# A fused vision-and-text network on one core: the slice stage as one pipeline over chunks, and a combined transpose-and-transform in the Fourier layers

## The chip, the cores and the metric

The kernel runs on one core of one Trainium2 chip. The metric is the device time of one execution in microseconds (us). TensorE is called PE here (PEld is its loading of the stationary operand), VectorE DVE, ScalarE ACT, GpSimd POOL, SyncE SP. A matmul names its stationary operand first (K rows by M columns are loaded), then streams N columns of the moving operand. A float32 matmul appears in the profile as two instructions; a transpose through PE appears as one.

## The reference

Eight samples of 576 tokens (64 from a Fourier neural operator over an image, 512 given as text) with 64 features pass five stages, each normed and added to the residual `h`. What the change touches is the first and the third:

```python
# first: four Fourier layers, then two 1x1 convolutions
x_ft = rfft2(x); lo/hi = einsum(x_ft[corner 12x12], w); back = irfft2(out_ft)   # per layer
...
# third: slice attention, per sample and head (8 heads, 64 slices g, 64 features)
fx_mid = x @ W_fx + b_fx;  x_mid = x @ W_x + b_x
slice_weights = softmax((x_mid @ W_slice + b_slice) / temp)          # over g
slice_token = einsum('bhnc,bhng->bhgc', fx_mid, slice_weights)
slice_token = slice_token / (slice_weights.sum(n) + 1e-5)
q, k, v = slice_token @ W_q, slice_token @ W_k, slice_token @ W_v
attn = softmax(q k^T * 64**-0.5);  out_slice = attn @ v
out_x = einsum('bhgc,bhng->bhnc', out_slice, slice_weights)
h = h + out_x(heads joined) @ W_out + b_out
# fourth and fifth: multi-query attention on layernorm(h), mixture of experts on layernorm(h)
```

## The kernel before

`early_fusion_kernel` runs stages one after the other, each in a `Block` of its own, at whose end all engines meet: `fno_stage` (Fourier layers), `load_tokens`, `norm_stage` 0, `l1_stage` (the long one), `fanin_norm_stage`, `slice_stage`, `norm_stage` 1, `mqa_stage`, `norm_stage` 2, `moe_stage`, `store_tokens`. Inside a block the order of each engine is the order in which the code is written, and waits are on semaphores. There is no planner.

**Fourier layers.** Each of four layers is a list of named steps (`fno_steps`), and each step fills PSUM banks of a ring of six; a bank is emptied by DVE or ACT in turn ("va"), and PE waits for the bank six fills back. From L518 on a layer does: `inv_y` (16 fills of two matmuls with N 256, L522), then `turn_r` (16 fills of four transposes of `relu_u`, L537), each followed, two fills later, by `project` (four small matmuls, L528), then `fwd_y` (8 fills of eight matmuls with `relu_u` stationary and `fy` moving, N 48, L550), `turn_x` (L557), `fwd_x` (L563), `mix2` (L569). The last layer stops after `project`.

**Slice stage.** The tokens of a sample lie in five chunks of 128, 128, 128, 128 and 64 rows. DVE, ACT and PE run a loop of four iterations (`Fori`), two samples each. In an iteration PE makes logits for ten chunks (L1825), DVE subtracts the maxima (L1726, L1728), ACT exponentiates (L1785), DVE sums, inverts and multiplies (L1734, L1736, L1738), PE transposes the weights (L1832), pools with N 65 (L1839), transposes the pooled tokens (L1845), applies `W_fx` (L1850), `W_q`, `W_k`, and `W_v W_out` (L1853, L1855, L1859), the scores (L1864), transposes (L1870), multiplies (L1876) and makes the output with N 64 (L1883); DVE adds it to `res` (L1770). Each step is done for both samples before the next, so the loop walks through its steps as phases. The weights of the stage are loaded at its start (L1682), after which DVE and PE prepare `wxs` and `wvo`. `norm_stage` 1 then norms all of `res` and PE transposes it into `xt`, which `mqa_stage` reads.

## Time and profile before

| | us |
|---|---|
| median of 3 runs (6929.83 to 6943.42) | 6937.0 |
| the profiled execution | 6939.7 |
| its span | 6938.0 |
| Fourier layers, 0 to 397.8 | 397.8 |
| slice stage, 5503.5 to 5887.1 | 383.6 |
| norm stage 1, 5887.1 to 5912.8 | 25.7 |

The sections of the page say: PE is busy for 6540.4 us (94%) of the span, DVE 81%, ACT 75%. The mean granted clock of PE was 0.943 of full speed. A busy PE isn't a PE at its peak; the granted clock of a stretch (PEclk, 1.00 is 2.4 GHz and 0.50 is 1.2 GHz) says how fast it was. Lines are those of the program above.

### The profile page before, as it was taken

The numbers are of one execution on the slowest core, as the hardware profiler recorded it, in microseconds if no ns is written. First come the engines' busy times: TensorE is split into PE (matmuls) and PEld (weight loads), VectorE is DVE, ScalarE is ACT, GpSimd is POOL, SyncE is SP. The second block draws the span as 40 slices with busy tenths as digits, with TensorE's granted clock in tenths as the row PEclk, the third lists the DMA queues.
The fourth block names the chain that finished last, engine by engine and source line by source line (L and its number), as shares of the span: only waits on it lengthen the run. The fifth ranks groups of instructions, "written<-read, shape, count | busy, mean of one in ns | idle before, by whom it ended". The sixth has DMA issues, their size and how long they took to land. (4 is left out here: it accounts for less than half of the span.)

```text
span 6938.0 us, 216847 instructions
## 1 busy us (share of the span) xinstructions
PE 6540.4 (94%) x88694; PEld 4444.5 (64%) x88694; DVE 5630.6 (81%) x7379; ACT 5173.0 (75%) x4420; POOL 342.0 (5%) x383
## 2 busy tenths in 40 slices
PE   8869999999999999999999999999999687899978
PEld 6746666666666666666666666666666466465546
DVE  3259999999999999999999999999999644455545
ACT  2149998998999899899989998998999311455531
POOL 0011111000000000000000000001000000000000
PEclk8789999999999999999999999999999755899978
DMA  2011110110111011011101110110111000000000
GB/s 64 29 32 36 41 38 25 38 41 25 35 41 38 25 36 43 27 33 40 39 23 36 42 34 27 39 40 25 37 40 36 5 0 0 17 22 21 28 32 7
DMA packets 111399, 215.08 MB, mean 31 GB/s; under 512 B 20163, under 2 KB 32942, under 8 KB 109937
## 3 DMA queue, kind: packets, MB, share of 16 engines
q1 hardware_dynamic: 106606, 188.48, 9.0%
q8 instruction: 736, 12.06, 0.7%
q0 software_dynamic: 576, 9.44, 0.4%
q10 hardware_dynamic: 3278, 3.44, 0.2%
q14 instruction: 203, 1.66, 0.1%
HBM read 175.24 MB, written 21.36 MB: 28 GB/s over the span
## 5 line engine op out<-in xcount | busy, mean ns | idle before, releaser
L1361 PE MATMUL l_score<-l_unit,l_sel 128*32 128x288 f32 x67584 | 4301.2, 408 | 64.2 <-DVE l_unit L1077 37.8
L1208 ACT ACTIVATE l_unit<-l_q,l_xdup 128x2304 f32<-128x2304 f32 x1920 | 4118.1, 2208 | 109.6 <-PE l_score L1361 73.8
L1361 PEld LDWEIGHTS l_score<-l_unit,l_sel 128*32 128x32 f32 x67584 | 2804.2, 109 | 1413.0 <-issue 340.7
L1077 DVE TENSOR_SCALAR l_unit<-l_q,l_xdup 128x2304 f32<-128x2304 f32 x2304 | 3229.7, 1409 | 63.6 <-PE l_score L1361 61.2
L1119 DVE SCALAR_TENSOR_TENSOR l_wide_acc<-l_row,l_minus_k,l_wide_acc 128x576 f32<-128x576 f32 x1512 | 1217.0, 808 | 0.0
L2062 DVE TENSOR_REDUCE mq_mx<-mq_wide 128x1 f32<-128x576 f32 (+1 forms) x320 | 240.4, 751 | 238.8 <-PE mq_wide L2231 238.7
L941 POOL TENSOR_TENSOR l_vbs<-l_vb,l_bvb 128x64 f32<-128x64 f32 x288 | 212.1, 737 | 3654.8 <-PE l_score L1385 3516.2
L1232 ACT ACTIVATE l_e<-l_e,l_vb 128x576 f32<-128x576 f32 x288 | 222.9, 774 | 181.3 <-DVE l_e L1130 166.1
L2152 ACT ACTIVATE mq_p<-mq_wide,mq_nmx 128x576 f32<-128x576 f32 (+1 forms) x320 | 234.0, 736 | 118.6 <-DVE mq_nmx L2064 118.6
L1240 ACT COPY l_at<-l_turn 128x512 f32<-128x512 f32 x288 | 166.8, 579 | 163.6 <-PE l_score L1385 142.4
L1377 PE MATMUL l_acc<-l_e,l_vbs 128*32 128x256 f32 (+1 forms) x2304 | 212.5, 407 | 2.8 <-DVE l_e L1153 2.8
L1160 DVE COPY l_at<-l_score 64x128 f32<-64x128 f32 x288 | 80.0, 278 | 161.4 <-PE l_score L1385 143.0
L2217 PE MATMUL mq_wide<-mq_keys,mq_q 64*128 64x384 f32 (+5 forms) x960 | 199.0, 486 | 12.1 <-DVE mq_last_vals L2054 3.9
L1385 PEld LDWEIGHTS l_turn<-ident,l_e 128*128 128x128 f32 x1152 | 121.2, 141 | 134.2 <-issue 134.2
L1130 DVE TENSOR_TENSOR l_e<-l_score,l_minus_qsum 128x576 f32<-128x576 f32 x264 | 195.8, 742 | 3.2 <-PE l_score L1361 3.2
L1385 PE MATMUL l_turn<-ident,l_e 128*128 128x128 f32 x1152 | 189.7, 287 | 0.0
L2245 PE MATMUL mq_turned<-ident,mq_p 128*128 128x128 f32 (+1 forms) x1280 | 182.3, 269 | 3.7 <-DVE mq_c_out L2088 0.9
L2217 PEld LDWEIGHTS mq_wide<-mq_keys,mq_q 64*128 64x128 f32 (+1 forms) x960 | 96.2, 176 | 128.1 <-issue 41.2
L1401 PEld LDWEIGHTS l_score<-l_at,l_vf 128*64 128x64 f32 x3840 | 162.3, 138 | 23.1 <-issue 23.1
L1401 PE MATMUL l_score<-l_at,l_vf 128*64 128x96 f32 x3840 | 171.3, 249 | 0.8 <-ACT l_at L1240 0.8
L2245 PEld LDWEIGHTS mq_turned<-ident,mq_p 128*128 128x128 f32 (+1 forms) x1280 | 133.7, 141 | 35.1 <-issue 31.3
L2142 ACT COPY mq_pt<-mq_turned 128x128 f32<-128x128 f32 (+1 forms) x160 | 40.9, 255 | 154.0 <-PE mq_turned L2250 154.0
(351 smaller groups left out, 4555.4 us busy)
## 6 DMA issues: line engine op xcount, KB each, us to landing
l_row<-q_scratch SPq DMA_DIRECT2D x512, 288.0 KB
q_scratch<-l_signed_q SPq DMA_DIRECT2D x72, 144.0 KB, 4.1
fno_w_modes<-in_f_modes POOLq DMA_DIRECT2D x4, 2304.0 KB, 9.4
mq_cr<-ctx_scratch SPq DMA_DIRECT2D x8, 1152.0 KB, 5.4
ctx_scratch<-mq_c_out SPq DMA_DIRECT2D x8, 1024.0 KB, 4.3
fno_lhs<-fno_spec SPq DMA_DIRECT2D x32, 72.0 KB, 2.2
fno_lhs<-fno_spec ACTq DMA_DIRECT2D x32, 72.0 KB, 2.3
ctx_scratch<-mq_c_out SPq DMA_DIRECT2D x8, 128.0 KB, 4.3
```

Source lines behind the costliest of these rows:

```text
L1077: nc.vector.tensor_scalar(unit[:, (KEYS * p + g) % RING, :, :].rearrange("p a t -> p (a t)"), q[:].rearrange("p a t -> p (a t)"), xdup[:, ...
L1119: nc.vector.scalar_tensor_tensor(out=wide[:, a, :], in0=row[:, w % ROWS_AHEAD, :], scalar=kt[:, a, w:w + 1], in1=wide[:, a, :], op0=ALU.ma ...
L1208: nc.scalar.activation(unit[:, (KEYS * p + g) % RING, :, :].rearrange("p a t -> p (a t)"), q[:].rearrange("p a t -> p (a t)"), ACT.Relu, b ...
L1232: nc.scalar.activation(e[:, k, :], e[:, k, :], ACT.Exp, bias=vb[:, t, S:S + 1], scale=-SCALE, accum_out=z[:, k:k + 1]).then_inc(s_e, 1)
L1361: last = mm(score[32 * j:32 * j + 32, 2 * (p % 3) + half, 0:288], sel[:, j, 15 - g:47 - g], unit[:, (KEYS * p + g) % RING, j, 288 * half:2 ...
L1377: mm(acc[p0 + f:p0 + f + 32, 0:t1 - t0], vbs[:, k, f:f + 32], e[:, k, t0:t1], start=(t == 0), stop=False, tile_position=(0, p0 + f), skip_ ...
L1385: last = nc.tensor.transpose(out, e[:, k, 128 * c:128 * c + rows], ident[:])
L1401: last = mm(score[64 * h:64 * h + 64, bank, 0:KEYS * BODY], vf[:, c, 128 * hp + 64 * h:128 * hp + 64 * h + 64], at[:, :, c, rows:rows + 16 ...
L2062: nc.vector.tensor_reduce(mx[0:r, i:i + 1], wide[0:r, x:x + T], AX, ALU.max).then_inc(s_mx, 1)
L2152: nc.scalar.activation(p[0:r, n % 3, T * h:T * h + T], wide[0:r, x:x + T], ACT.Exp, bias=nmx[0:r, i:i + 1], scale=SCALE, accum_out=z[0:r, ...
L2217: mm(wide[0:r, x:y], q[half, k, hp, t0:t1], keys[half, k, x - x0[h]:y - x0[h]], start=True, stop=True, tile_position=(64 * h, 0))
L2245: i = turn(out[:, 128 * j:128 * j + r], p[0:r, m % 3, x:x + 128], ident[0:r, 0:r])
```

## The change

Three things change.

1. **Fourier layers.** `turn_r` and `fwd_y` become one step, `both`: 32 fills of two matmuls with `relu_u` stationary and `turn_fy` (the identity and `fy` side by side, N 176) moving. Each fill is emptied by two copies of one engine, into `r_t` and `g_y`. `g_y` is kept in another order, so `turn_x` reads its stationary operand with a step of 12 elements. `fwd_x` and `mix2` make six fills of 2/3 the size where they made four. In the last layer `inv_y` takes the tokens as stationary and `by` as moving, so that its result lies turned already; `turn_r` is gone there.

2. **Slice stage.** The loop over pairs of samples becomes one unrolled sequence of 54 slots `s`. In slot `s` DVE centres chunk `s` and divides chunk `s - 1`; PE makes the logits of chunk `s` and transposes and pools chunk `s - 2`. The steps that come once a sample `b` stand in the slots `5b + 7 + r` with r from 0 to 5, those that come once a pair `P` of samples in the slots `10P + 18 + q` with q from 0 to 5 (the output, the residual, the norm that was `norm_stage` 1, and the transposes into `xt`). Pooling takes `xn` (now 128 wide, its upper 64 columns all ones) as stationary and the weights as moving (N 512), so one matmul a chunk gives the pooled features of all heads in rows 0 to 63 and the normalizer 64 times over in rows 64 to 127. `W_q W_k^T` and `W_fx` are multiplied together ahead of the pipeline (`wqk`), likewise `W_fx W_v W_out` (`wvo`). The output takes the weights as moving (N 288).

3. **Around it.** The weights of the slice stage are loaded by SP during `fanin_norm_stage`; the ring of banks has six members, and two more banks hold the pools. POOL writes ones into 64 columns of `xn` instead of one at the start of `fanin_norm_stage`. `norm_stage` 1 is now the one ahead of `moe_stage`.

```diff
 fno_steps():
-    steps = [... ("inv_y", 16), ("turn_r", 16), ("fwd_y", 8), ("turn_x", 6), ("fwd_x", 4), ("mix2", 4)]
+    steps = [... ("inv_y", 16), ("both", 32), ("turn_x", 6), ("fwd_x", 6), ("mix2", 6)]
...
-            for k, src in mine("turn_r", 16):
-                move(r_t[:, k % 8, :], src).then_inc(done, 1)
...
+            for x, src in mine("both", 32):
+                new = src[:, 0:352].rearrange("p (g n) -> p g n", g=2)
+                move(r_t[:, x // 2 % 8, 256 * (x % 2):256 * (x % 2) + 256].rearrange("p (g n) -> p g n", g=2), new[:, :, 0:128])
+                move(g_y[:, :, x, :], new[:, :, 128:176]).then_inc(done, 1)
...
+                        if last:
+                            i = mm(out[:, at], t_y[:, k, 128 * j:128 * j + 128], by[:].rearrange("p j n -> p (j n)"), start=True, stop=True)
...
+                if not last:
+                    for x in range(32):
+                        emptied(pe, l, FIRST["inv_y"] + x // 2)
+                        out = fill("both", x)
+                        for g in range(2):
+                            i = mm(out[:, 176 * g:176 * g + 176], relu_u[:, x, 128 * g:128 * g + 128], turn_fy[:], start=True, stop=True)
+                        i.then_inc(s_full, 1)
+                        if x % 2 and x >= 5:
+                            project(x // 2 - 2)
...
 slice_stage, DVE:
+            def slices(b):
+                k = b % 2
+                v.wait_ge(s_pool, 5 * b + 5)
+                nc.vector.tensor_scalar(norm[S:128, :], pool_bank[S:128, k, :], 1e-5, None, ALU.add).then_inc(s_norm, 1)
+                v.wait_ge(s_norm, b + 1)
+                nc.vector.reciprocal(rnorm[S:128, :], norm[S:128, :]).then_inc(s_rnorm, 1)
+                v.wait_ge(s_rnorm, b + 1)
+                nc.vector.tensor_copy(rnorm[0:S, :], rnorm[S:128, :]).then_inc(s_moved, 1)
...
+                nc.vector.tensor_tensor(pt[:, k, :], pool_bank[:, k, :], rnorm[:], ALU.mult).then_inc(s_pt, 1)
...
+            for s in range(END):
+                if s < CHUNKS:
+                    centre(s)
+                for b, r in at(s):
+                    if r == 0:
+                        slices(b)
+                    if r == 2:
+                        att_centre(b)
+                    if r == 3:
+                        att_divide(b)
+                for P, q in pair_at(s):
+                    if q == 1:
+                        added(P)
+                    if q == 2:
+                        variance(P)
+                    if q == 3:
+                        normed(P)
+                if 0 <= s - 1 < CHUNKS:
+                    divide(s - 1)
...
 slice_stage, PE, slot s:
+                    mm(fill("logit", s)[0:r, :], xt[:, b, 128 * c:128 * c + r], wxs[:], start=True, stop=True).then_inc(s_full, 1)
...
+                    if r == 1:
+                        pe.wait_ge(s_pt, b + 1)
+                        out = fill("u", b)
...
+                    if q == 0:
+                        pe.wait_ge(*emptied(("ow", 2 * P + 1)))
+                        pe.wait_ge(*emptied(("turn_w", 10 * P + 9)))
+                        for x in range(2):
+                            out = fill("out", P, x)
+                            for hp in range(4):
+                                for k in range(2):
+                                    i = mm(out[64 * k:64 * k + 64, 0:H], ow[:, k, 64 * hp:64 * hp + 64], wt[:, P % 2, k, hp, H * x:H * x + H],
+                                           start=(hp == 0), stop=(hp == 3), tile_position=(0, 64 * k), skip_group_check=True)
...
+                    pe.wait_ge(s_prob, m + 1)
+                    out = fill("turn_w", m)
...
+                    mm(pool_bank[:, b % 2, :], xn[0:r, m, :], w[0:r, m % W, :], start=(c == 0), stop=(c == 4)).then_inc(s_pool, 1)
...
 fanin_norm_stage:
-            nc.gpsimd.memset(xn[:, :, S:S + 1], 1.0).then_inc(s_one, 1)
+            nc.gpsimd.memset(xn[:, :, S:128], 1.0).then_inc(s_one, 1)
+            for t, a in sw.loads:
+                sp.dma_start(t, a).then_inc(sw.loaded, 16)
```

On PE, from the last rounds of `turn_r` into `fwd_y` of a Fourier layer, before (`fno_bank` is the ring, `fno_mid` the bank of `project`; x4 is four matmuls in a row):

```order
L225 REGISTER_ALU
L528 MATMUL fno_mid<-fno_r_t,fno_proj 32x128 x4
L537 MATMUL fno_bank<-fno_ident,fno_relu_u 128x128 x4
L225 REGISTER_ALU
L528 MATMUL fno_mid<-fno_r_t,fno_proj 32x128 x4
L225 REGISTER_ALU
L528 MATMUL fno_mid<-fno_r_t,fno_proj 32x128 x4
L225 REGISTER_ALU
L528 MATMUL fno_mid<-fno_r_t,fno_proj 32x128 x4
L550 MATMUL fno_bank<-fno_fy,fno_relu_u 128x48 x48
```

And the same place after the change:

```order
L530 MATMUL fno_mid<-fno_r_t,fno_proj 32x128 x4
L551 MATMUL fno_bank<-fno_turn_fy,fno_relu_u 128x176 x4
L228 REGISTER_ALU x2
L530 MATMUL fno_mid<-fno_r_t,fno_proj 32x128 x4
L551 MATMUL fno_bank<-fno_turn_fy,fno_relu_u 128x176 x4
L228 REGISTER_ALU x2
L530 MATMUL fno_mid<-fno_r_t,fno_proj 32x128 x4
L228 REGISTER_ALU x2
L530 MATMUL fno_mid<-fno_r_t,fno_proj 32x128 x4
L228 REGISTER_ALU x2
L530 MATMUL fno_mid<-fno_r_t,fno_proj 32x128 x4
L565 MATMUL fno_bank<-fno_turn_fy,fno_t_x 128x128 x24
```

Between two rounds of `project` there stand four transposes (one instruction each) before, and four matmuls of N 176 (two instructions each) after; the 64 matmuls of N 48 that followed are gone.

On PE in the slice stage, before, from the last pooling matmuls of an iteration (`sl_w` the weights, `sl_pt`, `sl_tok`, `sl_att_t` tiles of the sample steps, `sl_ow` the projected attention):

```order
L1839 MATMUL sl_bank<-xn,sl_w 128x65 x16
L583 REGISTER_ALU x2
L1845 MATMUL sl_bank<-ident,sl_pooled 65x128 x4
L583 REGISTER_ALU x2
L1845 MATMUL sl_bank<-ident,sl_pooled 65x128 x4
L583 REGISTER_ALU
L1850 MATMUL sl_bank<-sl_pt,sl_wfx 64x64 x8
L583 REGISTER_ALU
L1850 MATMUL sl_bank<-sl_pt,sl_wfx 64x64 x8
L583 REGISTER_ALU x2
L1853 MATMUL sl_bank<-sl_tok,sl_wq 64x512
```

After the change, the slots 18 and 19, of which slot 18 holds the output of the first pair (L2003):

```order
L1960 MATMUL sl_bank<-sl_wxs,xt 128x512
L1969 MATMUL sl_bank<-sl_pt,sl_wqk 65x64 x8
L1973 MATMUL sl_bank<-sl_wvo,sl_pt 64x64 x8
L2003 MATMUL sl_bank<-sl_wt,sl_ow 64x288 x16
L2028 MATMUL sl_bank<-ident,sl_w 128x128 x4
L2032 MATMUL sl_pool<-sl_w,xn 128x512
L1960 MATMUL sl_bank<-sl_wxs,xt 64x512
L1979 MATMUL sl_bank<-sl_pt,sl_us 64x64 x8
L2011 MATMUL sl_bank<-ident,sl_z 128x128 x4
L2013 MATMUL sl_bank<-ident,sl_z 64x128
L2028 MATMUL sl_bank<-ident,sl_w 128x128 x4
L2032 MATMUL sl_pool<-sl_w,xn 128x512
```

What stood in phases over ten chunks (pooling, sample steps, output) now stands between the logits (L1960) and the transposes (L2028) of single chunks.

On DVE, after the change, slot 7 with the normalizer of the first sample, and the start of slot 8 (`sl_norm` is 64 rows of 512; before, the normalizer was 128 rows of 4, L1745):

```order
L1762 TENSOR_REDUCE sl_mx<-sl_bank 128x8
L1766 TENSOR_TENSOR sl_w<-sl_bank,sl_mx 128x512
L1781 TENSOR_SCALAR sl_norm<-sl_pool 64x512
L1783 RECIPROCAL sl_rnorm<-sl_norm 64x512
L1785 COPY sl_rnorm<-sl_rnorm 64x512
L1789 TENSOR_TENSOR sl_pt<-sl_pool,sl_rnorm 128x512
L1772 TENSOR_REDUCE sl_sm<-sl_w 128x8
L1774 RECIPROCAL sl_rs<-sl_sm 128x8
L1776 TENSOR_TENSOR sl_w<-sl_w,sl_rs 128x512
L1762 TENSOR_REDUCE sl_mx<-sl_bank 128x8
L1766 TENSOR_TENSOR sl_w<-sl_bank,sl_mx 128x512
```

The four rows L1781 to L1789 stand between the centring of chunk 7 and the division of chunk 6.

## Rows read from the trace of the kernel before

**Rows 1.** Windows by stage: stretch, its length, busy time of each engine, PEclk, DMA.
```profile
5503.50:5887.10 383.60, 306.76 (x1538) 233.76 (x1538) 167.54 (x319) 75.64 (x124) 1.56 (x3) 0.59 0.01 2
5887.10:5912.80 25.70, 9.95 (x40) 5.27 (x40) 17.38 (x28) 7.49 (x13) 4.21 (x3) 0.50 0.00 0
```

**Rows 2.** Waits in the slice loop: who waited for whom, total, times, longest.
```profile
DVE sl_nrm L1743 <- PE sl_bank L1839: 81.2, 8, 11.1
DVE res L1770 <- PE sl_bank L1883: 61.0, 8, 7.7
```

**Rows 3.** Timeline of PE, second slice iteration: start, length, line, form, count.
```profile
5628.39 1.09 PE L1832 MATMUL sl_bank<-ident,sl_w 128*128 128x128 f32 x4 [6.55 <-DVE sl_w L1738]
...
5665.17 3.68 PE L1850 MATMUL sl_bank<-sl_pt,sl_wfx 65*64 65x64 f32 x32
5668.64 3.59 PE L1853 MATMUL sl_bank<-sl_tok,sl_wq 128*64 128x512 f32 x4
...
5683.77 1.97 PE L1876 MATMUL sl_bank<-sl_vo,sl_att_t 64*64 64x64 f32 x32
5685.67 16.20 PE L1883 MATMUL sl_bank<-sl_ow,sl_wt 128*128 128x64 f32 x80
```

**Rows 4.** Windows inside the second slice iteration.
```profile
5613.00:5622.00 9.00, 8.84 (x19) 2.96 (x17) 8.61 (x14) 3.78 (x6) 0.00 (x0) 0.94 0.00 0
...
5628.00:5643.00 15.00, 9.98 (x41) 6.76 (x41) 13.40 (x28) 5.06 (x9) 0.00 (x0) 0.50 0.00 0
5643.00:5663.00 20.00, 20.00 (x81) 18.16 (x80) 0.77 (x3) 0.37 (x1) 0.00 (x0) 0.50 0.00 0
```

**Rows 5.** Groups by form, slice stage: busy us, mean ns, idle before.
```profile
L1728 DVE TENSOR_TENSOR sl_w<-sl_bank,sl_mx 128x512 f32<-128x512 f32 x32 | 22.1, 691 | 1.1
...
L1726 DVE TENSOR_REDUCE sl_mx<-sl_bank 128x8 f32<-128x512 f32 x32 | 21.8, 681 | 7.6 <-PE sl_bank L1825 7.6
...
L1785 ACT ACTIVATE sl_w<-sl_w 128x512 f32<-128x512 f32 x32 | 20.1, 629 | 99.9 <-DVE sl_w L1728 99.9
...
L1736 DVE RECIPROCAL sl_rs<-sl_sm 128x8 f32<-128x8 f32 x32 | 6.5, 203 | 1.1
```

**Rows 6.** Groups by form, fan-in stage.
```profile
L1470 DVE RECIPROCAL fan_gate<-fan_den 128x576 f32<-128x576 f32 x4 | 15.0, 3753 | 0.1
...
L1481 DVE TENSOR_REDUCE fan_total<-res 128x10 f32<-128x640 f32 x4 | 3.3, 820 | 0.1
```

**Rows 7.** Timeline of the fan-in stage, two runs of L1554.
```profile
5442.33 2.19 PE L1554 MATMUL fan_o<-o_key_t,fan_fold 128*64 128x288 f32 x8 [4.77 <-DMA fan_bias<-in_l_fanb]
...
5462.57 1.19 PE L1554 MATMUL fan_o<-o_key_t,fan_fold 128*64 128x288 f32 x8 [2.90 <-DVE fan_y L1474]
```

**Rows 8.** Timeline of PE, third Fourier layer.
```profile
245.76 5.62 PE L507 MATMUL fno_bank<-fno_bx,fno_v_in 128*128 128x128 f32 x48 [0.74 <-ACT fno_v_in L303]
...
255.88 13.98 PE L522 MATMUL fno_bank<-fno_t_y,fno_by 96*128 96x256 f32 x64
...
272.04 0.43 PE L528 MATMUL fno_mid<-fno_r_t,fno_proj 128*32 128x128 f32 x8
272.40 0.66 PE L537 MATMUL fno_bank<-fno_ident,fno_relu_u 128*128 128x128 f32 x4
272.98 0.43 PE L528 MATMUL fno_mid<-fno_r_t,fno_proj 128*32 128x128 f32 x8
...
284.45 23.20 PE L550 MATMUL fno_bank<-fno_fy,fno_relu_u 128*128 128x48 f32 x128
```

**Rows 9.** Windows in the same layer.
```profile
284.00:287.00 3.00, 2.91 (x31) 2.71 (x31) 0.53 (x1) 0.04 (x1) 0.00 (x0) 1.00 0.02 5
...
290.00:307.00 17.00, 17.00 (x81) 17.00 (x81) 1.67 (x3) 0.98 (x2) 0.00 (x0) 0.50 0.00 0
```

**Rows 10.** Timeline of PE after L550 in the third layer.
```profile
308.30 5.18 PE L557 MATMUL fno_bank<-fno_ident,fno_t_x 128*128 128x128 f32 x24 [0.65 <-ACT fno_t_x L303]
```

**Rows 11.** Timeline of PE, first logit matmul of the slice loop.
```profile
5518.48 2.05 PE L1825 MATMUL sl_bank<-sl_wxs,sl_xs 128*128 128x512 f32 x2 [4.46 <-DVE sl_xs L1714]
```

More of the change, by code:

```diff
@@ L160, in fno_steps @@
 def fno_steps():
-    steps = [("proj", 1), ("modes", 3), ("mix1", 6), ("inv_x", 6), ("turn_y", 8), ("inv_y", 16), ("turn_r", 16),
-             ("fwd_y", 8), ("turn_x", 6), ("fwd_x", 4), ("mix2", 4)]
+    steps = [("proj", 1), ("modes", 3), ("mix1", 6), ("inv_x", 6), ("turn_y", 8), ("inv_y", 16), ("both", 32),
+             ("turn_x", 6), ("fwd_x", 6), ("mix2", 6)]
     first, owners = {}, []
@@ L458, in _ @@
             pe.wait_ge(s_pv, 11)
-            for k in range(4):
-                mm(bank[:, 2 + k, 0:288], lift[:, k // 2, :], img_x[:, 288 * (k % 2):288 * (k % 2) + 288], start=True, stop=True).then_inc(s_pre, 1)
+            for k in range(6):
+                mm(bank[:, (2 + k) % 6, 0:192], lift[:, k // 3, :], img_x[:, 192 * (k % 3):192 * (k % 3) + 192], start=True, stop=True).then_inc(s_pre, 1)
             for h in range(2):
@@ L516, in layer @@
                     i.then_inc(s_full, 1)
[L518 to L525 removed]
+                def project(k):
+                    if last:
+                        emptied(pe, l, FIRST["inv_y"] + k)
+                    else:
+                        for x in (2 * k, 2 * k + 1):
+                            emptied(pe, l, FIRST["both"] + x)
                     at = 128 * (k // 2 % 4)
@@ L544, in layer @@
                     return
-                for k in range(8):
-                    out = fill("fwd_y", k)
-                    for j in range(8):
-                        g, xh = k // 4, 8 * (k % 4) + j
-                        i = mm(out[:, 48 * j:48 * j + 48], relu_u[:, xh, 128 * g:128 * g + 128], fy[:], start=True, stop=True)
-                    i.then_inc(s_full, 1)
-                step_in_sbuf(pe, l, "fwd_y", 8)
+                step_in_sbuf(pe, l, "both", 32)
                 for k in range(6):
@@ L1654, in slice_stage @@
-        ow = pair("ow", [128, 256])
-        bank = ctx.enter_context(nc.psum_tensor("sl_bank", [128, ring.size, 512], F32))
-        s_w = sem("weights"); s_zero = sem("padding"); s_pre = sem("pre_pe"); s_pv = sem("pre_v"); s_xs = sem("xs"); s_full = sem("full")
+        rtemp = sb("rtemp", [65, 8]); wxs = sb("wxs", [128, 512]); vo_w = sb("vo_w", [S, 512]); a_w = sb("a_w", [S, S]); g_w = sb("g_w", [S, 520])
+        wqk = sb("wqk", [65, 520]); wvo = sb("wvo", [65, 512]); eps = sb("eps", [128, 1])
@@ L1661, in slice_stage, with emptied @@
+        s_tot = sem("total"); s_mean = sem("mean"); s_cen = sem("centred"); s_sq = sem("squares"); s_var = sem("var"); s_std = sem("std")
+        s_rstd = sem("rstd"); s_xn = sem("xn")
         emptied_sem = {"v": s_ev, "a": s_ea}
-        NW = 16 * (9 + 1)
-        def emptied(eng, n, *fills):
-            for who, count in ring.latest(fills):
-                wait_apart(eng, (s_w, NW), emptied_sem[who], n * ring.per[who] + count)
+        def emptied(fill):
+            n = f_at[fill]
+            return emptied_sem[owner[n]], owner[:n + 1].count(owner[n])
@@ L1669, in heads, with bank_of, full @@
+        def bank_of(fill):
+            return bank[:, f_at[fill] % RING, :]
+        def full(fill):
+            return s_full, f_at[fill] + 1
         def heads(ap):
             return ap.rearrange("p (h g) -> p h g", h=8)
[L1672 to L1677 removed]
@@ L1679, in _, with chunk, rows, by_chunk @@
-        @block.sync
-        def _(sp):
-            for t, name in loads:
-                sp.dma_start(t[:], d[name]).then_inc(s_w, 16)
-            sp.dma_start(bslice[S:S + 1, :], d["s_bslice"]).then_inc(s_w, 16)
+        def chunk(s):
+            b, c = divmod(s, 5)
+            return b, c, min(T, 128 * c + 128) - 128 * c
+        def rows(P):
+            return slice(10 * P, 10 * P + 10)
+        def by_chunk(a):
+            return a.rearrange("p (k c) f -> p c k f", k=2)
+        block = ctx.enter_context(nc.Block())
@@ L1878, in _ @@
-                for k in range(2):
-                    out = fill("out", k, reads=["ow"])
-                    for c in range(5):
-                        r = rows_of(c)
-                        for hp in range(4):
-                            i = mm(out[0:r, 64 * c:64 * c + 64], wt[k][:, hp, 128 * c:128 * c + r], ow[k][:, 64 * hp:64 * hp + 64],
-                                   start=(hp == 0), stop=(hp == 3))
-                    i.then_inc(s_full, 1)
+                    if c == 0 and b >= 2:
+                        pe.wait_ge(s_pt, b - 1)
```

557 lines of the change are left out of this document (315 added, 242 removed).

## The prediction

> **What bounds the kernel now.** I read the windows by stage first, then the waits, the timeline of one slice iteration and of one Fourier layer, and last the groups by form, for prices. The change touches the slice stage, the norm behind it and the Fourier layers; the long stage between them, the query attention and the experts run the same instructions. The slice stage takes 383.6 us and the norm 25.7 [rows 1], 409.3 together. In the slice stage PE is busy for 306.8 us, but at a mean granted clock of 0.59, and DVE for 167.5. The reader is to see phases there, not one bound: DVE waits 81.2 us for the pooling and 61.0 for the output [rows 2], and both phases run at 0.50, 1.2 GHz, although PE is busy without a gap [rows 4]. They stream few columns for each load of 128: the output takes 16.2 us for 80 instructions of N 64 [rows 3]. Where the logits stream N 512, the clock is 0.94 and 19 instructions take 8.84 us, 0.47 each [rows 4]. In a Fourier layer the same happens to L550 (N 48): 23.2 us [rows 8], after a start at 1.00 then 0.50 [rows 9].
>
> **Fourier layers.** From the end of L522 (255.88 + 13.98 = 269.86) to the end of L550 (284.45 + 23.20 = 307.65) are 37.8 us. A project is 0.36 us (272.04 to 272.40), four transposes 0.58 (272.40 to 272.98) [rows 8]. After: 32 fills of two matmuls with N 176, four instructions. At the full clock an instruction costs 5.62/48 = 0.117 us with N 128 and 13.98/64 = 0.218 with N 256 [rows 8], so 0.155 with N 176, and 32 x 4 x 0.155 + 16 x 0.36 = 25.6 us. That is 12.2 less in each of three layers. DVE and ACT must empty a fill each per 1.6 us, two copies of 0.7 at most together (0.69 for 512 elements, rows 5), so they stay hidden. With nothing that streams 48 columns ahead of it, turn_x starts at the full clock: 24 transposes at 0.145 instead of 5.18 us [rows 10], 1.7 less, three times. The last layer loses the transposes: the 0.58 of each of 16 rounds, 9.3 us, and the start of that step. Sum: 36.6 + 5.1 + 9.3 = 51 us. Bounds: if the clock fell to 0.50 in the new step, its instructions would double to 0.31, 39.7 + 5.8 = 45.5 us, a loss of 7.7 a layer, and 9.3 - 23 = -14 in all (a loss). On the other side fwd_x could stay warm for longer, 2 us a layer: 57. I take 51, since N 128 and N 256 of the same step list run at 1.00.
>
> The Trainium skill (TensorE: Matmul & The Clock Gate, Part 3) says that a load of the stationary operand overlaps running matmuls only if they use other row groups, and these matmuls use all rows. The trace disagrees here: 0.218 for N 256 and 0.117 for N 128 leave 0.016 us beside the columns [rows 8], where a load alone holds L550 at 2.91/31 = 0.094 [rows 9]. It is a rival below.
>
> **Slice stage, work on DVE.** A chunk costs 0.68 + 0.69 + 0.68 + 0.20 + 0.69 = 2.94 us (the reduction, the subtraction, the second reduction taken like the first, the inverse, the product) [rows 5], 40 of them 117.6. What is new and dear is the normalizer: L1783 inverts 64 rows of 512 elements where L1745 had four elements. A reciprocal took 3.753 us for 576 elements [rows 6] and 0.203 for 8 [rows 5], 6.25 ns an element, so 3.35 for 512. With the addition (0.68), the copy to the lower rows (not in the trace; 0.4 if it runs like the cheapest, 0.69 like the dearest pass over 512, I take 0.4) and the product (0.69) it makes 5.1 a sample. The attention softmax adds 1.36 + 1.55. So 8.0 a sample, 64.2 in all. A pair adds its residual and norm: passes of 0.82 over 640 elements [rows 6], four of them, and smaller ones, 4.6; 18.5. DVE: 200.3 us, more than the 167.5 + 17.4 of before.
>
> **Work on PE.** Per chunk four instructions of N 512 (logits, pooling) and four transposes. At the full clock 4 x 0.45 + 0.58 = 2.4 us; at half 4 x 0.90 (3.59 us for four) + 1.09 = 4.7 [rows 3]. Per sample: u and vo, 32 instructions, 3.7 [rows 3], I take 2.1 at the full clock; scores, transposes, ow 1.0 each (L1876: 1.97 for two samples). Per pair the output: 32 instructions of N 288 in two column groups, 1.19/8 to 2.19/8 each [rows 7], 4.8 or 8.8; transposes 2.3 or 3.9. Per pair of samples (ten slots) PE needs 41 us warm and 73 cold, DVE 50.1. ACT has some forty steps at 0.63 or less [rows 5], 25 at most: hidden. So DVE bounds a warm pipeline and PE a cold one.
>
> **Where DVE waits.** The matmuls of u wait for sl_pt; behind them in PE's queue stand vo, the output in slot 18 + 10P, the transposes, the pooling and then the logits of the next slot, for which DVE waits. From sl_pt on DVE has a division and one slot, 1.6 + 2.9 = 4.5 us. PE has 2.1 + 4.8 + 1.5 + 0.9 = 9.3 warm in the output slot: a wait of 4.8; before that PE idles for over 3 us under the reciprocal, so I expect it cold for the first part, 3 us more: 8. In the slots 8, 13, 23, 33 without output: 2.1 + 0.8 + 1.5 + 0.9 = 5.3, a wait of 0.8 warm, 5 cold; I take 3. Until chunk 39 is centred three output slots (18, 28, 38) and four others pass: 24 + 12 = 36 us. Semaphore steps 0.1 a slot: 4. DVE's work until then is 200.3 less 16 that comes later: 184. Together 224.
>
> **Start and end.** The weights are there already. PE then does three runs of 16 small instructions (0.115 each), 1.8 + 0.2 + 1.8 for the wider ones and waits 1.2 for ACT's copies: 10.5, with the block's start and the first logits 12.8; before, the first logits started 15.0 us into the stage [rows 11]. After chunk 39 comes a chain without company: division and the rest 3.9, last transposes and pooling 2.0, DVE 12.7 (5.1 + 1.4 + 1.6 + 2.8 + 0.8 + 1.0), PE cold 3.7 + 3 x 1.0 + 8.8 + 1.4 + 2.8 = 19.7, ACT eight steps at 0.63 or less [rows 5], 4.5, and hand-overs 1: 44 us. Stage: 12.8 + 224 + 44 = 281, against 409.3: 128 us less. The wider memset on POOL (2560 elements instead of 40) runs while the fan-in stage waits 4.77 us for its weights [rows 7], so I put it at nothing; uncovered, about 2.
>
> **Sum.** 51 + 128 = 179 less than the profiled 6939.7: 6761; the profiled execution lies 2.7 above the median, so 6758. Bounds of the slice part: all warm, waits 3 x 4.8 + 4 x 0.8 = 18, stage 261, 148 less. All cold: 73 instead of 50 for ten slots, 331, 78 less.
>
> **Rivals.**
> - *Cold pipeline.* PE idles under each reciprocal and drops to 1.2 GHz in every sample. For it: transposes at 66% busy stay at 0.50 [rows 4]. Against: once cold, PE is the bound, is never idle, and 512-column streams brought 0.94. Time: 6939.7 - 51 - 78 - 3 = 6808.
> - *Warm pipeline.* The idle stretches don't drop the clock. Time: 6939.7 - 51 - 148 - 3 = 6738.
> - *Loads don't overlap.* An instruction of N 176 costs 0.094 + 0.155 = 0.249: 32 x 4 x 0.249 + 5.8 = 37.7 us, so nothing is won in three layers. Against: L522 and L507. Time: 51 - 37 = 14 and 128, 6939.7 - 142 - 3 = 6795. By that rule of the Trainium skill (TensorE: Matmul & The Clock Gate, Part 3) this is the outcome.
> - *Lockstep, slower.* The chain of one chunk (logits 1.8, centring 1.4, exponential 0.6, division 1.6, transposes 1.1, copy 0.6, pooling 1.8 = 8.9 us) isn't overlapped, because the ring of six or the five buffers of weights hold PE back. 40 x 8.9 = 356, plus 17 a sample and 17 a pair, 204, plus start and end 57: 617, 208 more than before; less 51, 7094. It turns to slower when DVE's waits up to chunk 39 pass 409 + 51 - 13 - 44 - 184 = 219 us, where I have 40. Against it: two fills a slot, so the bank of logits s was freed by the centring of s - 3.
>
> **Numbers.** The measurement tells about 0.2% (14 us) from no change. Forecast, mixed clock, 0.5; warm 0.17; cold 0.2; no overlap 0.09; lockstep 0.03; the rest 0.01. The range holds the forecast, the warm case and most of the cold one: 6725 to 6822. Faster by over 0.2%: 0.96; within: 0.01; slower: 0.03.
>
> **What would show it.** The profile after: L1783 eight times at about 3.35 us; L551 at 0.155 us an instruction and a clock of 1.00; DVE busy for about 200 us in a slice stage of 281, with waits of 5 to 10 us for L1960 behind each L2003; a granted clock of 0.7 to 0.9 there. I am wrong if the clock stays at 0.50, if DVE waits in slots without an output or L1969, or if the wide reciprocal is cheaper.

## The result, and the profile after

The changed kernel takes 6747.7 us (median of 4 runs, 6745.23 to 6749.18) against 6936.1: a ratio of 0.9728 with an interval of 0.9711 to 0.9745. The prediction was 6758, range 6725 to 6822. Its profiled execution has a span of 6747.5 us, 190.5 less than the 6938.0 of before. Cut at the first instruction on POOL of each block, that is:

| Stretch | Before, us | After, us | Difference | Forecast |
|---|---|---|---|---|
| Fourier layers (from the start) | 397.8 | 352.4 | -45.4 | -51 |
| Norm and long stage | 5040.4 | 5036.8 | -3.6 | 0 |
| Fan-in | 65.5 | 65.4 | -0.1 | 0 |
| Slice stage (before: with norm) | 409.2 | 275.9 | -133.3 | -128 |
| Query attention, norm, experts | 1025.1 | 1017.0 | -8.1 | 0 |

In the windows of the slice stage the stretch is first the whole stage, then DVE's first centring to chunk 39's, then what follows it; two short ones after that hold the wait under an inverse and the slot behind it, and the last three PE's work behind another inverse (sample 2), up to the end of the first pair's output. The columns are the length, the busy time of PE, PEld, DVE, ACT and POOL, and the granted clock.

```profile
5454.60:5730.50 275.90, 210.74 (x1140) 122.76 (x1140) 195.35 (x309) 89.27 (x165) 0.61 (x2) 0.77 0.00 1
5467.10:5681.10 214.00, 170.31 (x911) 97.16 (x911) 170.31 (x269) 69.38 (x130) 0.00 (x0) 0.82 0.00 1
5681.10:5730.50 49.40, 28.60 (x173) 17.63 (x171) 22.62 (x36) 16.17 (x29) 0.00 (x0) 0.64 0.00 0
5574.00:5579.00 5.00, 1.03 (x3) 0.19 (x1) 4.90 (x4) 1.92 (x5) 0.00 (x0) 0.95 0.00 0
5579.00:5588.00 9.00, 8.72 (x44) 5.81 (x45) 4.49 (x9) 2.94 (x6) 0.00 (x0) 0.50 0.00 0
...
5546.30:5547.40 1.10, 1.01 (x16) 1.01 (x16) 1.03 (x4) 0.00 (x0) 0.00 (x0) 1.00 0.00 0
5547.40:5549.00 1.60, 1.60 (x20) 1.53 (x20) 1.56 (x3) 0.00 (x0) 0.00 (x0) 0.60 0.00 0
5549.00:5552.00 3.00, 3.00 (x20) 2.50 (x20) 1.71 (x4) 1.58 (x3) 0.00 (x0) 0.64 0.00 0
5552.00:5555.00 3.00, 3.00 (x24) 2.14 (x20) 0.00 (x0) 1.24 (x3) 0.00 (x0) 1.00 0.00 0
```

[Rows 1] had the old stage at a clock of 0.59 with DVE busy for 44% of it. Here DVE is busy for 170.3 of 214.0 us, and the clock is 0.82; in the tail it is 0.64. The fourth and fifth rows show how the clock falls: PE is busy for 1.03 of 5 us, and then runs at 0.50 for the whole next slot. In the last four PE has waited less, starts at 1.00, and has a mean clock of 0.60 and 0.64 over the next 4.6 us before it is at 1.00 again.

The waits in the stage (who waited for whom, total, times, longest) and, by form, the inverse and the copy behind it (busy, mean ns, idle before):

```profile
DVE sl_mx L1762 <- PE sl_bank L1960: 46.2, 13, 8.3
...
PE sl_bank L1969 <- DVE sl_pt L1789: 24.8, 8, 4.2
...
DVE res L1813 <- PE sl_bank L2011: 11.7, 1, 11.7
```

```profile
L1783 DVE RECIPROCAL sl_rnorm<-sl_norm 64x512 f32<-64x512 f32 x8 | 26.8, 3349 | 0.3
...
L1785 DVE COPY sl_rnorm<-sl_rnorm 64x512 f32<-64x512 f32 x8 | 3.4, 422 | 0.3
```

The 81.2 and 61.0 us of [rows 2] are gone. Of the 46.2, 8.3 are the stage's start, which leaves 37.9. The timeline of PE after, a Fourier layer and two samples (start, length, line, form, count):

```profile
246.09 3.74 PE L551 MATMUL fno_bank<-fno_turn_fy,fno_relu_u 128*128 128x176 f32 x24
249.77 0.42 PE L530 MATMUL fno_mid<-fno_r_t,fno_proj 128*32 128x128 f32 x8
250.12 1.46 PE L551 MATMUL fno_bank<-fno_turn_fy,fno_relu_u 128*128 128x176 f32 x8
251.51 0.43 PE L530 MATMUL fno_mid<-fno_r_t,fno_proj 128*32 128x128 f32 x8
...
273.50 3.31 PE L565 MATMUL fno_bank<-fno_turn_fy,fno_t_x 128*128 128x128 f32 x24
...
5543.18 1.59 PE L1960 MATMUL sl_bank<-sl_wxs,xt 128*128 128x512 f32 x2
5546.39 1.16 PE L1969 MATMUL sl_bank<-sl_pt,sl_wqk 65*65 65x64 f32 x16 [1.61 <-DVE sl_pt L1789]
...
5549.05 5.09 PE L2003 MATMUL sl_bank<-sl_wt,sl_ow 128*64 128x288 f32 x31
...
5574.01 1.02 PE L1960 MATMUL sl_bank<-sl_wxs,xt 128*128 128x512 f32 x2
5579.28 2.02 PE L1969 MATMUL sl_bank<-sl_pt,sl_wqk 65*65 65x64 f32 x16 [4.25 <-DVE sl_pt L1789]
...
5587.12 1.84 PE L1960 MATMUL sl_bank<-sl_wxs,xt 128*64 128x512 f32 x2
```

and of DVE where it waits:

```profile
5556.62 0.68 DVE L1762 TENSOR_REDUCE sl_mx<-sl_bank 64x8 f32<-64x512 f32 x1 [5.85 <-PE sl_bank L1960]
...
5574.69 3.35 DVE L1783 RECIPROCAL sl_rnorm<-sl_norm 64x512 f32<-64x512 f32 x1
...
5578.53 0.69 DVE L1789 TENSOR_TENSOR sl_pt<-sl_pool,sl_rnorm 128x512 f32<-128x512 f32 x1
5579.14 0.68 DVE L1772 TENSOR_REDUCE sl_sm<-sl_w 128x8 f32<-128x512 f32 x1
...
5588.99 0.68 DVE L1762 TENSOR_REDUCE sl_mx<-sl_bank 64x8 f32<-64x512 f32 x1 [5.33 <-PE sl_bank L1960]
```

The reader is to see two kinds of sample. Samples are counted from 0. Ahead of sample 2 the logits take 1.59 us, PE is cold until somewhere in them, and then waits only 1.61 us for sl_pt; u takes 1.16 us at 1.00, and the output, part of it at the lower clock, 5.09 (4.10 wherever it ran at 1.00, in later runs). Ahead of sample 3 the logits take 1.02, PE is done at 5575.03, hardly behind the start of the inverse, and waits 4.25 us; u takes 2.02 and the logits at the end of the queue 1.84. DVE waits about as long behind the second, which has no output, as behind the first.

### The profile page after: what moved, and what is told of

The parts are those of the page before. It is cut to its first block and busy times, and to the rows that moved or that the text cites. A ratio compares the mean times of both kernels' runs of the same rounds, so it can differ in the third digit from the quotient of the medians.

```text
span 6747.5 us, 215105 instructions
## 1 busy us (share of the span) xinstructions
PE 6382.2 (95%) x88016; PEld 4277.6 (63%) x88016; DVE 5646.1 (84%) x7412; ACT 5179.6 (77%) x4503; POOL 334.3 (5%) x379
```

## Experiments

All stand on the changed kernel. The table gives the median of each, the length of its Fourier and its slice stage in the profile, and DVE's waits in the slice stage for the logits (without the 8.3 of the start).

| Run | Median, us | Fourier | Slice | DVE for logits |
|---|---|---|---|---|
| changed | 6747.7 | 352.4 | 275.9 | 37.9 |
| changed again | 6753.0 | 355.7 | 270.5 | 33.6 |
| slice part only | 6794.2 | 403.3 | 276.3 | 38.1 |
| logits ahead | 6746.5 | 354.3 | 268.0 | 0 |
| warm | 6736.4 | 354.0 | 255.8 | 19.8 |
| cheap inverse | 6710.7 | 350.8 | 238.4 | 23.8 |
| ahead and later | 6734.6 | 354.4 | 261.5 | 8.5 |
| the same, warm | 6738.1 | 352.0 | 260.9 | 10.2 |
| inverse on ACT | 6762.4 | 351.9 | 287.3 | 54.1 |
| projections in pairs | 6742.1 | 341.8 | 266.1 | 28.1 |
| warm, pairs, output later | 6711.3 | 341.9 | 245.3 | 8.6 |
| fours, warm tail | 6709.2 | 341.1 | 242.0 | 9.1 |
| output in two slots | 6704.4 | 337.0 | 242.3 | 9.1 |

Three things ask for caution. The slice stage of the same instructions took 275.9, 276.3, 270.5 and 266.1 us in four executions (changed, slice part only, changed again, pairs), so one profile tells nothing below some 10 us there. The difference is all in DVE's waits for the logits: without them it is 238.0, 238.2, 236.9 and 238.0. The long stage lay between 5034.6 and 5044.3. And the runs were made in several series: the kernel before took 6936.1 us beside the first result, 6935.9 beside the first four runs, 6931.3 beside the next four and 6929.9 beside the last four, while the changed kernel took 6747.7 and 6753.0. A difference of some 5 us between medians of different series is no difference, and verdicts on a few microseconds go by rows of single instructions.

### The slice part alone

```diff
-    steps = [..., ("inv_y", 16), ("both", 32), ("turn_x", 6), ("fwd_x", 6), ("mix2", 6)]
+    steps = [..., ("inv_y", 16), ("turn_r", 16), ("fwd_y", 8), ("turn_x", 6), ("fwd_x", 4), ("mix2", 4)]
     ... and all of fno_constants and fno_stage as in the kernel before
```

> The changed kernel with the Fourier layers of the kernel before (constants, step list and stage); slice stage, fan-in and behind as changed. If the parts add up as the trace shows, the Fourier stage gives its 45.4 us back and nothing else moves: 6747.7 + 45 = 6793, slice stage 276. Rival: some 12 us of the gain stand outside both changed stages (3.6 in the long stage behind the Fourier layers, 8.1 behind the slice stage); if those come from the Fourier part, 6797 to 6805.

6794.2 us (6787.5 to 6803.3): 46.5 more than the changed kernel, as the Fourier stage showed (45.4). The two parts add up. In its profile the Fourier stage took 403.3 us, 50.9 more than in the changed kernel and 5.5 more than the same instructions took before, so the 45.4 is not good to better than some 5. The 8.1 us behind the slice stage don't come from the Fourier part: that stretch took 1017.4 us here and 1017.0 in the changed kernel (1013.1 to 1021.6 in the other runs).

No run divides the 133 us of the slice stage further, between the order of the steps, the pooling with N 512 and the weights multiplied together ahead of it. The windows say only what all of it did together: clock 0.59 to 0.77, and a DVE that had waited 142 us for pooling and output.

### Is it the order of PE's queue?

```diff
 for s in range(END):
-    if s < CHUNKS:
-        b, c, r = chunk(s)
-        mm(fill("logit", s)[0:r, :], ...)
+    for t in ([0] if s == 0 else []) + ([s + 1] if s + 1 < CHUNKS else []):
+        b, c, r = chunk(t)
+        mm(fill("logit", t)[0:r, :], ...)
     ... u, vo, scores, output of slot s
```

> The logits of slot s + 1 are issued ahead of the sample's and the pair's matmuls of slot s, so that PE's queue no longer puts u, vo and the output ahead of what DVE waits for. Theory A (queue order): DVE waits 38 us for logits in twelve places behind the first; one slot of cover (2.9 us) more leaves about 2 to 3 us in each of three output slots and nothing in the others, so 25 to 30 us less: 6720. Theory B (PE is the bound whenever it is cold, so the wait only moves one slot on): less than 8 us less, 6740 to 6748, and DVE waits as long in the slot behind.

6746.5 us (6743.3 to 6753.2): nothing gained in the median, theory B's number; the stage of 268.0 us is within the spread of unaltered ones. The waits of this run, whose lines are shifted by ten (L1989 are the scores, L1970 the logits):

```profile
DVE sl_amx L1805 <- PE sl_bank L1989: 38.6, 8, 7.3
...
DVE sl_mx L1772 <- PE sl_bank L1970: 8.3, 1, 8.3
```

DVE no longer waits for logits inside the stage, and waits 38.6 us for the scores instead, in eight places, 7.1 of them in the tail. That leaves 31.5 where 37.9 had been. The wait had only changed its name: the scores stand behind the same u, vo and output. The next run gives them a slot of cover too.

```diff
-    if r == 2:
+    if r == 3:
         att_centre(b)
-    return [(P, s - 10 * P - 18) ...]
+    return [(P, s - 10 * P - 19) ...]
     ... att_divide, turn_a and ow at r + 1 too
```

> Logits one slot ahead as in the run before, and DVE takes the scores one slot later too (its two passes, the exponential, the division, the transposes, ow and the pair's steps behind them all move by one slot, so the output no longer stands in a slot with u). With the logits alone moved, DVE waited 38.6 us for the scores instead, behind the same matmuls in PE's queue. Theory A (a wait for whatever stands behind u in PE's queue; it goes when all that DVE takes has one slot of cover): waits inside the stage under 15 us, 6718 to 6728. Theory B (PE, cold under the inverse, has too much work): waits stay above 30 us wherever they are put, 6740 to 6750.

6734.6 us (6728.0 to 6739.7), 13 less than the changed kernel, of which some 5 may be the series. Neither theory's number. The waits in its stage (lines again shifted by ten):

```profile
DVE res L1823 <- PE sl_bank L2021: 26.1, 4, 11.8
PE sl_bank L1979 <- DVE sl_pt L1799: 24.4, 8, 4.1
...
DVE sl_mx L1772 <- PE sl_bank L1970: 16.8, 8, 8.3
```

Of what is in the loop 8.5 us for logits and 14.3 for the residual (26.1 without the tail's 11.8) stay. So the order of the queue is worth at most some 15 us of the 38: the stage of 261.5 is 5 below the shortest unaltered one and 15 below the longest. PE still waits 24.4 us for sl_pt.

### Is it the clock?

```diff
-    pe.wait_ge(s_pt, b + 1)
     out = fill("u", b)
+    for _ in range(3):
+        mm(out[:, :], ident[:], wxs[:], start=True, stop=True)
+    pe.wait_ge(s_pt, b + 1)
```

> Three matmuls of N 512 into the bank of u while PE waits for sl_pt, their result overwritten by u. Theory A (the idle time under the reciprocal costs the clock): u and vo fall from 4.0 to 2.1 us and what stands behind them from 5.4 to 2.9 in the five samples that run at 0.50; the samples behind an output slot, where PE waits only 1.6 us, start up to 1.2 us later. Together 10 to 16 us less: 6735. Theory B (three more matmuls only lengthen PE's queue, the clock falls all the same): 3 x 0.9 us later where PE had 4.2 us to spare, no gain, up to 5 us more: 6748 to 6753.

6736.4 us (6731.8 to 6742.5), 11 less, as theory A had it. The timeline of PE for the same sample 3 (L1968 are the added matmuls), and DVE's waits:

```profile
5569.76 2.74 PE L1968 MATMUL sl_bank<-sl_wxs,ident 128*128 128x512 f32 x6
5574.02 1.16 PE L1971 MATMUL sl_bank<-sl_pt,sl_wqk 65*65 65x64 f32 x16 [1.52 <-DVE sl_pt L1789]
...
5578.36 1.07 PE L1960 MATMUL sl_bank<-sl_wxs,xt 128*64 128x512 f32 x2
```

```profile
DVE sl_mx L1762 <- PE sl_bank L1960: 28.1, 11, 8.3
```

The added matmuls take 2.74 us of a gap of 4.25. Behind them u takes 1.16 and the logits 1.07, half of the 2.02 and 1.84 of before, and PE still has to wait 1.52 us, so they delay nothing here. In three of the eight samples (1, 5 and 7) no wait is left ahead of u. The waits for logits are 18.1 us less and the stage 20 less than in the changed kernel's profile; against the four unaltered stages the gain is 10 to 20. In all eight samples u now takes 1.11 to 1.16 us, which no unaltered execution has, and that shows the clock as the cause.

Both remedies together:

> The same with the three matmuls of N 512 ahead of u that keep the clock up. By theory A DVE is then the bound with hardly a wait until chunk 39: 12.8 + 184 + 6 + a tail of some 44, stage about 248, 28 less than 276: 6718 to 6725, little better than without them. By theory B the clock is what counts and this run is 10 us or more faster than the one without them.

6738.1 us (6735.2 to 6744.6): no better than either, and neither theory's number. The waits:

```profile
DVE res L1823 <- PE sl_bank L2023: 25.3, 4, 11.0
...
DVE sl_mx L1772 <- PE sl_bank L1970: 18.5, 7, 8.3
...
PE sl_bank L1985 <- DVE sl_w L1776: 11.5, 6, 2.4
```

DVE waits 14.3 us for the residual in the loop (25.3 less the tail's 11.0), and PE waits 11.5 us ahead of vo (L1985) for DVE's centring (L1776), six times. With the logits one slot ahead, vo falls on the bank whose logits DVE has yet to centre: the ring of six banks is now what holds PE. That reading is from these rows; no run with a larger ring was made.

### The price of the wide inverse

```diff
-    nc.vector.reciprocal(rnorm[S:128, :], norm[S:128, :])
+    nc.vector.tensor_scalar(rnorm[S:128, :], norm[S:128, :], 1.0 / 64.0, None, ALU.mult)
```

> The inverse of the normalizer (64 rows of 512 elements) is replaced by a multiplication by 1/64 (a pass like the addition ahead of it), so the slice tokens are not normalised and the output differs from the reference from there on. Theory A: 8 x (3.35 - 0.69) = 21 us off DVE, all of it on the path, and PE's idle time ahead of u falls from 4.2 to 1.6 us, which keeps it warm in more samples, 5 to 10 more: 6717 to 6727. Theory B (DVE then waits that much longer for PE, which is the bound): under 8 us, 6740 to 6748.

This kernel leaves out the normalisation of the slice tokens. 6710.7 us (6707.8 to 6714.2), 37 less: more than both theories. DVE's waits:

```profile
DVE sl_mx L1762 <- PE sl_bank L1960: 32.1, 11, 8.3
```

21 us are the eight inverses themselves. Of the other 16, 14.1 are waits for the logits (23.8 where 37.9 had been), and u took 1.11 to 1.16 us in seven of eight samples; as some 10 us of such waits also come and go between executions, the 16 are good only to that.

Then the inverse as exp(-ln(x)) on ACT:

```diff
-    nc.vector.reciprocal(rnorm[S:128, :], norm[S:128, :])
+    nc.scalar.activation(rnorm[S:128, :], norm[S:128, :], ACT.Ln)
+    nc.scalar.activation(rnorm[S:128, :], rnorm[S:128, :], ACT.Exp, scale=-1.0)
     ... on DVE the copy and the product of the normalizer stand behind the division
```

> The inverse of the normalizer as exp(-ln(x)) on ACT, which waits 128 us in the stage, in place of DVE's 3.35 us; DVE goes on with the division of the chunk before and takes the normalizer up behind it. With the inverse replaced by a cheap pass the time was 6710.7, 37 less than the changed kernel. Theory A (DVE's 3.35 us are on the path, ACT's idle time is free): two steps of 0.6 and up to two table loads of 1.28 us, of which DVE sees 1 to 2 us, 6712 to 6725. Theory B (ACT then is late with the exponential that DVE's division waits for, and with u): 2.6 us of loads a sample come back as waits, 6735 to 6745.

6762.4 us (6759.2 to 6765.0), 15 more than the changed kernel, beyond theory B. The timeline of ACT at one sample, and the waits:

```profile
5490.45 1.28 ACT L1885 ACT_TABLE_LOAD   x1
5491.75 0.63 ACT L1885 ACTIVATE sl_rnorm<-sl_norm 64x512 f32<-64x512 f32 x1
5492.39 1.28 ACT L1887 ACT_TABLE_LOAD   x1
5493.69 0.63 ACT L1887 ACTIVATE sl_rnorm<-sl_rnorm 64x512 f32<-64x512 f32 x1
```

```profile
DVE sl_mx L1762 <- PE sl_bank L1969: 62.4, 14, 9.0
...
PE sl_bank L1978 <- DVE sl_pt L1790: 26.5, 8, 4.8
...
DVE sl_rnorm L1786 <- ACT sl_rnorm L1887: 21.4, 8, 4.7
```

From 5490.45 to 5494.32 are 3.87 us, where DVE's inverse took 3.35. DVE is busy for 169.3 us in the stage, 26 less than the 195.4 of the changed kernel, and the stage is 11 longer. The sum closes: 26 less of work, 21.4 of waits for ACT's inverse, and 16 more of waits for the logits. PE waits 26.5 us for sl_pt where it waited 24.8, and is as cold as before (0.74 in the stage, 0.77 there). So taking the inverse off DVE gains nothing as long as DVE and PE both wait for it: what it costs is less its time on DVE than its time between the last pooling and u. By the Trainium skill (ScalarE: Activation LUTs, Table sets: the hidden batching unit) a logarithm and an exponential need one table load, since one set holds both. The trace has two of 1.28 us a sample (L1885, L1887): here each of the two has a load ahead of it. No run has the inverse on ACT without the second load.

### Changes of operand in the Fourier layers

```diff
-    if x % 2 and x >= 5:
-        project(x // 2 - 2)
+    if x % 4 == 3 and x >= 7:
+        project(x // 2 - 3)
+        project(x // 2 - 2)
     ... and the same in the last layer
```

> Fourier layers of the changed kernel with the projections issued two at a time. In its trace a project costs 0.36 us and the next four instructions of N 176 take 0.16 us more than their 0.153 each, and 0.19 more than 0.218 each in the last layer. Theory A (one load is not hidden at each change between 128x32 and 128x128 operands): half the changes, 7 x 0.16 x 3 + 7 x 0.19 = 4.7 us off the Fourier stage (352.4 to 347.7), 6743. Theory B (the 0.16 belongs to each project whatever stands around it): no change, 6747 to 6748.

6742.1 us (6735.2 to 6747.2). The timeline of the same layer:

```profile
240.49 4.94 PE L552 MATMUL fno_bank<-fno_turn_fy,fno_relu_u 128*128 128x176 f32 x32
245.36 0.64 PE L530 MATMUL fno_mid<-fno_r_t,fno_proj 128*32 128x128 f32 x16
245.93 2.65 PE L552 MATMUL fno_bank<-fno_turn_fy,fno_relu_u 128*128 128x176 f32 x16
...
265.34 3.31 PE L567 MATMUL fno_bank<-fno_turn_fy,fno_t_x 128*128 128x128 f32 x24
```

From the start of the step to L567 are 24.85 us, where the changed kernel has 27.41 (246.09 to 273.50). Groups of projections fell from 14 to 7: 0.37 us each. The last layer's step fell from 22.28 to 19.72 us, the same 2.56. Four times that is 10.2 us, the Fourier stage's 10.6. Theory A names the right place with half the price: I had read off 0.16 us behind a project, and the two projections now take 0.57 us together (245.36 to 245.93) where each took 0.35. What the engine does at such a change no row shows. The median shows only 5.6 of it, within the ranges of both.

### Together

```diff
     three matmuls ahead of u and projections in pairs, as above
-    return [(P, s - 10 * P - 18) ...]
+    return [(P, s - 10 * P - 20) ...]
```

> Three matmuls of N 512 ahead of u, projections two in a row, and the pair's steps (output, transposes, norm) two slots later, so that the output stands in the slot in which a sample has no matmuls. Alone, the first gave 11 us and a slice stage of 255.8, the second 10.5 us of the Fourier stage. In the first, DVE still waited 4.2 us in each of three output slots, since u, vo and the output (6.2 us of PE at the full clock) stood ahead of the logits. Theory A (spread, they fit beside DVE's work): the waits fall to about 2, stage 250, 6747.7 - 11 - 10 - 6 = 6720. Theory B (with the output two slots later the scores' or the residual's wait takes its place, as when the logits were moved): stage 256 to 260, 6726 to 6732.

6711.3 us (6708.9 to 6718.1), 36 less than the changed kernel and 42 less than it took beside this run (6753.0); a ratio of 0.9685 to before, interval 0.9672 to 0.9698. More than theory A had. The window from DVE's first centring to chunk 39's, and DVE's waits:

```profile
5459.00:5643.60 184.60, 160.38 (x921) 86.06 (x920) 170.17 (x269) 66.91 (x128) 0.00 (x0) 0.94 0.00 1
```

```profile
DVE sl_mx L1764 <- PE sl_bank L1962: 16.9, 12, 8.3
```

The clock is 0.94 instead of 0.82, 8.6 us of waits for logits are left of 37.9, and DVE, with the same 170 us of work, is busy for 92% of the stretch: it is now the bound. The output now has a slot to itself, so that nothing queues behind it and a sample's matmuls. That move was not run alone; the stage is 10.5 us shorter than with the added matmuls only (255.8), and the projections don't touch it. Next, the projections in fours and a warm tail:

> As the run before, with the projections four in a row and, behind the last chunk, three matmuls of N 512 ahead of the last sample's transposes and five ahead of the last pair's. A change of the projection cost 0.33 us where I had put 0.16, so four in a row take 4 x 4 x 0.33 = 5 us more off the Fourier stage (342 to 337). In the tail PE takes 6.6 us for the output at 0.50 and 4.1 at the full clock; Theory A (clock): 3 to 5 us off the tail, 6711 in all. Theory B (the added matmuls end later than what they cover, or the clock falls all the same): tail as before or 2 us longer, 6715 to 6718.

6709.2 us (6703.2 to 6713.5), within the spread of the run before. In the tail the output took 4.10 us instead of 6.99, as theory A says, and the step of the Fourier layer 23.85 us instead of 24.85, three groups fewer at 0.33 each; yet fwd_x, which nobody touched, took 8.27 us in that layer where it took 7.17 in the run before, and the Fourier stage was 341.1 instead of 341.9, not the 337 forecast.

Then the two halves of the output in two slots:

> As the run before, with the two halves of the output in two slots, 2 us of PE each, and what follows one slot later. Theory A (PE's surplus over DVE in one slot is what DVE waits for): the last waits of about 2 us in three output slots go, 4 to 6 us less than the run before. Theory B (PE and DVE already keep step there, the rest is DVE's own work): within 2 us of it, or 1 to 3 slower by ACT's two separate copies of the output.

6704.4 us (6698.1 to 6720.0), a ratio of 0.9675 to before, interval 0.9662 to 0.9688. The waits for logits stay at 9.1 us and the stage at 242.3: theory B. The median is the lowest of all; from the run before it isn't told apart, and the 4.9 us between them are matched by the Fourier stage (337.0 instead of 341.1), whose instructions are the same.

The unaltered kernel ran beside these three:

> The changed kernel once more, unaltered. With two projections in a row in the Fourier layers and nothing else altered, the slice stage took 266.1 us where it took 275.9 and 276.3 in the two executions before. Theory A (the stage's length depends on where the clock rises and falls in it, which differs from execution to execution): the stage may fall anywhere in 266 to 276, the median stays 6747 within 3. Theory B (the stage is repeatable to 1 us and the shorter one is due to the other kernel's state at its start): 276 again.

6753.0 us (6744.6 to 6758.6), 5 more than before where theory A had allowed 3; but the slice stage took 270.5 us, between the others, as it says, and not 276. The timeline of PE at samples 3 and 4:

```profile
5585.84 1.16 PE L1969 MATMUL sl_bank<-sl_pt,sl_wqk 65*65 65x64 f32 x16
...
5609.52 2.02 PE L1969 MATMUL sl_bank<-sl_pt,sl_wqk 65*65 65x64 f32 x16 [4.01 <-DVE sl_pt L1789]
```

Sample 3 (5585.84), cold before, has u in 1.16 us here with no wait ahead of it, and sample 4, which was warm, in 2.02 behind 4.01 us of waiting. Where the clock falls differs between executions of the same instructions, and some 10 us of the stage hang on it.

## Why the prediction was right, and where it was not

**Fourier layers (51 forecast, 45.4 measured).** The mechanism held: no wait of PE in the step, clock 1.00, 24 instructions of N 176 in 3.68 us (246.09 to 249.77), 0.153 each against 0.155. The load is hidden, so the rival "no overlap", with its 0.249 an instruction, is out. By the rule of the Trainium skill (TensorE: Matmul & The Clock Gate, Part 3) it would have been the outcome, and the trace disagrees here. turn_x took 3.31 us in each layer; I had reckoned with 5.18 before, which only the third layer had (4.25 and 5.11 in the others), so it gave 4.6 and not 5.1. The mis-sized term is the project: I took 0.36 us for it and counted nothing for the change of operand. A round of eight instructions and a project takes 1.74 us (249.77 to 251.51), not 1.60, so the step 27.4 and not 25.6; the last layer's round 1.42, not 1.23. Together 8 us. fwd_x gave 1.2 of it back over the three layers (21.8 instead of 23.0, less than it varies between executions), and 2 came from the stretches between mix2 and the next layer's inverse transform. Part of the price could have been read in the trace of before, where the last layer has twelve transposes in a row:

```profile
371.99 1.48 PE L537 MATMUL fno_bank<-fno_ident,fno_relu_u 128*128 128x128 f32 x12
373.40 0.43 PE L528 MATMUL fno_mid<-fno_r_t,fno_proj 128*32 128x128 f32 x8
```

These take 0.117 us each (371.99 to 373.40), and four of them beside a project 0.145 each.

**Slice stage (281 forecast, 275.9 measured).** The start took 12.5 us (12.8 forecast) and the inverse 3.349 (3.35). From the first centring to the last 214 us passed where I had 224. DVE was busy for 170.3 of them, where I had 184 and 4 for hand-overs. Of the 13.7 less, 6.6 are work that came in the tail (22.6 us of DVE, where I had 16). The other 7 are that passes start before the one ahead ends: two passes of 0.69 start 0.61 apart (5578.53 to 5579.14 in the rows above), which I had not taken from the timeline of before; the lengths of all passes add up to some 7 us more than the time in which DVE was busy. Hand-overs took 5.8 (214.0 less 170.3 and 37.9). The tail took 49.4 us, not 44: the last pair but one still had its residual and norm on DVE when chunk 39 was centred, 9.4 us until the last transposes where I had 3.9. The stage's bound for a warm pipeline adds up to 262 from its own terms, not 261.

**Waits of DVE (36 forecast, 37.9 measured).** The sum is right by luck. I had put 8 us behind each output and 3 behind each other sample, 24 and 12. Measured were 5.85, 5.85 and 5.84 behind the outputs (17.5), 3.07, 3.49, 5.33 and 5.28 behind the others (17.2), and 3.2 in other places. Behind an output PE was cold for a part, as I had it, but it cost 1 us and not 3: u ran at 1.00, then the mean clock was 0.60 and 0.64 up to 5552.00. With the clock held up by the added matmuls the waits behind the outputs were 4.2 us, where I had 4.8. For the others I had 0.8 warm and 5 cold, and took 3 as if they were mixed. All four had a slow u, and the waits of 3.07 and 3.49 are those of the first two, which have no step of a pair beside them. What decides is the state in which PE comes to the inverse. At the full clock PE is done when the inverse starts, waits 4.0 to 4.3 us, and the clock falls to 0.50 in that wait or within u (u 1.34 to 2.02); cold, it is still at work under the inverse, waits 1.6 to 1.7 us and starts u at 1.00. In this execution the samples with a slow u were the four without an output. In the second execution of the same kernel two of these (3 and 5) had u in 1.16 us and one with an output (4) in 2.02, and sample 6 came warm, waited 2.94 us and had u in 1.16; so the two kinds need not alternate. I had the two halves in the text, the idle time under the inverse and "once cold, PE is never idle", and took them for two rivals, where both happen in one execution. I wrote that waits in slots without an output would show me wrong, and on this step they do.

**The normalizer's price.** I counted it as 5.1 us on DVE. The runs show a second price, the idle time that it gives PE, worth 10 to 20 us in the stage, and that the first can be taken off DVE without any gain while the second stays.

**What I had at nothing.** The memset was hidden (fan-in 65.4 us). 8.1 us behind the slice stage were not forecast. In the rows of both traces 2.2 of them are the first matmul of the query attention, 3.8 us after the start of its stage instead of 6.0; 4.9 lie behind the query attention, in the norm and the experts, where the clock was slightly higher (0.82 against 0.80 in the last 197 us). Neither was tested, before has one profile only, and the stretch varied by 8.5 us between the runs. The same holds for the 3.6 us of the long stage, less than its own spread of 10.

**The total.** 179 us were forecast and 190.5 came in the profiles. The Fourier layers gave 5.6 less and the slice stage 5.3 more, which cancel; the 11.8 that remain stand in stretches that the change doesn't touch. That the median lies only 10 from the forecast owes something to that.

**Rivals.** The cold pipeline (6808) and the warm one (6738) were both partly there, as the forecast had it: clock 0.82 in the loop. Lockstep didn't come: DVE's waits were 38 us, far from 219.
